# A two-layer transformer kernel: keys and queries of the first attention evicted once and split by GpSimd in SBUF, maxima 12 steps ahead

## The chip, the cores and the metric

The program runs on the 8 cores of one Trainium2 chip. Each core works by itself: it gets one of the 2 batch entries whole, with its own quarter of the tokens put first, and writes that quarter of the output. The metric is the device time of the slowest core, in microseconds (us).

## The reference

Two layers, each with half a feed-forward block, attention, and half a feed-forward block again, all added to x. What matters here is the attention of the first layer, on 2048 tokens of 128 channels in each of 2 batch entries, and the feed-forward block before and behind it. In outline:

```python
# x: layer-normed. S = 4 interleaved groups of 512 tokens, H = 16 heads of d = 8
qkv = x @ w_qkv + b_qkv
qkv = _skiparse_1d_single(qkv, S)
q, k, v = (to_heads(t) for t in jnp.split(qkv, 3, axis=-1))
scores = jnp.einsum('bhqd,bhkd->bhqk', q, k) * scale
probs = jax.nn.softmax(scores, axis=-1)
out = jnp.einsum('bhqk,bhkd->bhqd', probs, v)
# heads joined, groups put back in order, then
return out @ w_o + b_o

# the feed-forward block: for each of 8 experts, hidden 128, inner 512
h = jax.nn.silu(x @ wg) * (x @ wu)
acc = acc + h @ wd
```

The second layer has 16 experts of width 64 with 2 chosen for each token, and attention of 8 heads of 64 with one shared key and value head. All is float32. The kernel multiplies in float16 pieces: a value is split into a high part and a low part, and three products (high x high, high x low, low x high) stand for one.

## The kernel before

**Steps.** `layer0_pe`, `layer0_act`, `layer0_pool` and `layer0_dve` run on TensorE, ScalarE, GpSimd and VectorE. Each is one loop over steps n, and in each step an engine issues its instructions in the order of the code. The engines are tied by semaphores alone. A step of the feed-forward block (256 of them, for the first block and the third, in groups of 512 tokens) is: three matmuls of gate (`L313`, `L314`, `L315` are the three products of `split3`), three of up, ScalarE's tanh or silu (`SG`), VectorE's products (the gated product `SG`, `L698`, where tanh is used, then `H32`), ScalarE's cast to the high part (`HH`), GpSimd's subtraction for the low part (`HL`, 128x512), and, four steps later, three matmuls of down. The gate matmuls of a step wait until VectorE's `SG` product of the step before has read their bank.

**Attention in the steps.** The first attention is laid over the feed-forward steps. Its own count is a = n - 67. There are 16 units u, each of 4 heads of one group of 512 tokens, and a unit takes UT = 8 steps. `unit_at(a, ahead)` gives the unit and its place in the 8 steps for an item that runs `ahead` steps before the scores. In each step:

- the scores of one pair of heads and 128 keys (two matmuls of 32 rows, `L1433`), then ScalarE's exp of 128x1024 (`P32`, `L1527`);
- the same products the other way round, of a unit `MLEAD0` steps ahead (`L1439`), from which VectorE takes the maxima (`MX`, `L1570`, 128x1024 to 128x2);
- in four of eight steps, the products with V (`L1451`, 4 column groups in float32).

At fixed places t in the unit (a mod 8): t=1 keys of the unit two units ahead (first half of the step) and its queries (end of the step); t=2 the turning of the finished outputs (`L1472`), their division (`RC`, `AO`), and the values; t=3 the scaling of the maxima into `MT` (`L1577`); t=4 their turning and their addition to the queries (`L1614`); t=5 to 0 the products with V. Every fourth unit, t=3 to t=0 also hold the closing of a group and its layer norm.

**Splitting keys and queries.** The weights are laid out so that the 128 output rows hold each head's 8 channels three times (and one row for the maximum). One copy must hold the low part and the others the high part, so that one 32-row matmul adds the three products. `PART` has a 1 in the rows of the low part. ScalarE writes `LO0` = float16 of PART x (PSUM + bias), the high part in those rows and 0 elsewhere; VectorE then reads PSUM again and writes PSUM + bias - `LO0` as float16 into `KA0` or `QA`.

**The shared bank.** Keys, queries, values, V products, turned outputs and more use one PSUM bank, `C_BANK`, one after the other. `claim_c(pe, freed, value)` makes TensorE wait for the semaphore that the user before named, then notes its own. Keys name `klo`, queries `qlo`: VectorE's subtraction.

```python
        def pair_heads(t):
            return (2, 3) if t % 2 else (0, 1)
```

## Time and profile before

| | |
|---|---|
| median of 3 runs | 1154.03 us (1153.73 to 1265.66) |
| the profiled execution | 1153.35 us, span of its slowest core 1151.6 us (the cores: 1146.7 to 1151.6) |
| busy over the span | TensorE 981.9 us, VectorE 873.9, ScalarE 658.4, GpSimd 556.4 |
| ScalarE in an attention step | tanh 0.60 us (`L633`), exp 1.02 (`L1527`), cast 0.62 (`L642`) |
| ScalarE, key and query evictions | 16 of 0.786 us, 16 of 0.782 |
| VectorE, key and query splits | 16 of 0.75 us each |

Only the run of 1265.66 is far from the others. The span runs from the first to the last instruction of a core; the device time has 1.75 us around it. Busy times of engines overlap, and matmuls are pipelined: a matmul of 512 columns is recorded as 0.38 us, while its successor starts 0.215 us after it.

### The profile page before, as it was taken

To read this page: it belongs to the slowest core of one execution; us is meant where nothing else is said; L and a number is where in the kernel's file an instruction comes from. 1 tells how busy PE (TensorE), PEld (TensorE's weight loads), DVE (VectorE), ACT (ScalarE), POOL (GpSimd) and SP (SyncE) were. 2 spreads that over 40 slices of the span, in tenths; PEclk is the share of its full clock that TensorE was granted. 3 is DMA by queue.
4 is the path that set the end of the run, shared out by engine and by line. 5 is a ranking of instruction groups with operands and counts; after the bars stand their busy time and mean duration, and the time that the engine had idled before them with its cause. 6 is when DMAs were issued, how large, how long until landed. Compare 5 with 4: busy or idle time off the path is not lost. (4 is left out here: it accounts for less than half of the span.)

```text
span 1151.6 us, 17439 instructions; the slowest of 8 cores (1146.7 to 1151.6 us)
## 1 busy us (share of the span) xinstructions
PE 981.9 (85%) x6022; PEld 420.0 (36%) x6022; DVE 873.9 (76%) x1561; ACT 658.4 (57%) x1102; POOL 556.4 (48%) x608
## 2 busy tenths in 40 slices
PE   5898998899889988899899999989776578889846
PEld 1443333333333332333233444434332144555522
DVE  5879688777887778777975565666689779899746
ACT  4664546566666665666567655545443167767823
POOL 3778643333333324333334474758454156666833
PEclk9999999999999999999999999999988689999967
DMA  9300000000000000000000000000000000000000
GB/s 247 94 11 1 1 1 1 1 1 1 1 1 1 1 1 1 1 1 1 1 1 1 1 1 1 1 1 1 1 1 1 0 1 2 1 1 1 2 0 10
DMA packets 16072, 11.44 MB, mean 10 GB/s; under 512 B 4176, under 2 KB 13296, under 8 KB 15984
## 3 DMA queue, kind: packets, MB, share of 16 engines
q1 hardware_dynamic: 15984, 10.33, 3.4%
q8 instruction: 48, 0.79, 0.3%
q14 instruction: 40, 0.33, 0.1%
HBM read 10.06 MB, written 0.26 MB: 9 GB/s over the span
## 5 line engine op out<-in xcount | busy, mean ns | idle before, releaser
L669 POOL TENSOR_TENSOR HL<-H,HH 128x512 f16<-128x512 f32 x256 | 298.0, 1168 | 373.9 <-ACT HH L642 373.8
L1570 DVE TENSOR_REDUCE MX<-PS 128x2 f32<-128x1024 f32 x128 | 156.5, 1222 | 61.1 <-PE PS L1439 60.4
L642 ACT CAST HH<-H 128x512 f16<-128x512 f32 x256 | 158.7, 620 | 17.6 <-DVE H L708 17.4
L633 ACT ACTIVATE SG<-PS 128x512 f32<-128x512 f32 x127 | 75.9, 597 | 152.2 <-PE PS L315 151.8
L708 DVE SCALAR_TENSOR_TENSOR H<-SG,PS 128x512 f32<-128x512 f32 x129 | 87.7, 682 | 79.3 <-PE PS L315 46.8
L1317 POOL TENSOR_TENSOR PL<-P,PH 128x512 f16<-128x512 f32 x96 | 116.8, 1235 | 58.5 <-ACT PH L1295 55.0
L630 ACT ACTIVATE SG<-PS 128x512 f32<-128x512 f32 x129 | 77.1, 598 | 115.9 <-PE PS L315 115.5
L1527 ACT ACTIVATE P<-PS 128x1024 f32<-128x1024 f32 x128 | 130.7, 1021 | 0.0
L313 PE MATMUL PS<-XTH,WG 128*128 128x512 f16 x256 | 98.7, 386 | 18.7 <-DVE SG L698 13.7
L313 PE MATMUL PS<-XTH,WU 128*128 128x512 f16 x256 | 99.0, 387 | 3.7 <-DVE H L708 3.5
L313 PE MATMUL PS<-HH,WD 128*128 128x512 f16 x256 | 97.4, 380 | 5.6 <-POOL HL L669 5.5
L1290 ACT ACTIVATE P<-PS 128x512 f32<-128x512 f32 x128 | 77.0, 604 | 40.7 <-PE PS L1228 38.6
L314 PE MATMUL PS<-XTL,WG 128*128 128x512 f16 x256 | 98.0, 383 | 0.0
L315 PE MATMUL PS<-XTH,WG 128*128 128x512 f16 x256 | 98.0, 383 | 0.0
L315 PE MATMUL PS<-XTH,WU 128*128 128x512 f16 x256 | 97.9, 382 | 0.0
L314 PE MATMUL PS<-XTL,WU 128*128 128x512 f16 x256 | 97.8, 382 | 0.0
L314 PE MATMUL PS<-HL,WD 128*128 128x512 f16 x256 | 97.3, 380 | 0.0
L315 PE MATMUL PS<-HH,WD 128*128 128x512 f16 x256 | 97.3, 380 | 0.0
L698 DVE SCALAR_TENSOR_TENSOR SG<-SG,PS 128x512 f32<-128x512 f32 x127 | 86.2, 679 | 13.1 <-ACT SG L633 13.1
L712 DVE TENSOR_TENSOR H<-SG,PS 128x512 f32<-128x512 f32 x127 | 86.8, 684 | 9.1 <-PE PS L315 5.7
L1165 DVE TENSOR_REDUCE MX<-PS 128x1 f32<-128x512 f32 x128 | 84.6, 681 | 3.9 <-PE PS L1157 3.3
L1157 PE MATMUL PS<-KA,Q 128*128 128x512 f16 x128 | 51.6, 410 | 30.1 <-DVE MX L1165 26.9
(255 smaller groups left out, 2017.7 us busy)
## 6 DMA issues: line engine op xcount, KB each, us to landing
WST<-in_L_ffn_Wg SPq DMA_DIRECT2D x8, 256.0 KB, 5.4
WST<-in_L_ffn_Wu SPq DMA_DIRECT2D x8, 256.0 KB, 5.7
WST<-in_L_ffn_Wd SPq DMA_DIRECT2D x8, 256.0 KB, 6.9
X<-in_L_attn_x SPq DMA_DIRECT2D x4, 256.0 KB, 7.0
RMD<-in_L_ffn_down_proj SPq DMA_DIRECT2D x1, 512.0 KB, 9.0
RWQ<-in_L_attn_Wq SPq DMA_DIRECT2D x1, 256.0 KB, 3.9
RWO<-in_L_attn_Wo SPq DMA_DIRECT2D x1, 256.0 KB, 4.5
out<-X SPq DMA_DIRECT2D x1, 256.0 KB, 2.3
```

The lines of the kernel that those rows point to most:

```text
L313: nc.tensor.matmul(out, w[0], x[0], start=start, stop=False, **kw)
L314: nc.tensor.matmul(out, w[0], x[1], start=False, stop=False, **kw)
L315: return nc.tensor.matmul(out, w[1], x[0], start=False, stop=stop, **kw)
L642: nc.scalar.copy(HH[:, m % 4, :], H32[:, m % 4, :]).then_inc(s["hi"], 1)
L669: nc.gpsimd.tensor_tensor(HL[:, m % 4, :], H32[:, m % 4, :], HH[:, m % 4, :], ALU.subtract).then_inc(s["h"], 1)
L698: nc.vector.scalar_tensor_tensor(out=SG[:, n % 2, :], in0=SG[:, n % 2, :], scalar=1.0, in1=PS[:, ffn_bank(n, 0), :], op0=ALU.add, op1=ALU. ...
L708: nc.vector.scalar_tensor_tensor(out=H32[:, n % 4, :], in0=SG[:, n % 2, :], scalar=2.0, in1=PS[:, ffn_bank(n, 1), :], op0=ALU.mult, op1=AL ...
L712: nc.vector.tensor_tensor(H32[:, n % 4, :], SG[:, n % 2, :], PS[:, ffn_bank(n, 1), :], ALU.mult).then_inc(s["prod"], 1)
L1165: nc.vector.reduce_max(MX1[:, u % 4, i * NG + kc:i * NG + kc + 1], PS[:, M_BANK + t % 2, :], AX.X)\
L1317: nc.gpsimd.tensor_tensor(PL[:, st % RP, :], P1[:, st % 4, :], PH[:, st % RP, :], ALU.subtract).then_inc(s["plp"], 1)
L1527: nc.scalar.activation(P32[:, slot:slot + 2, :], PS[:, S0_BANK:S0_BANK + 2, :], ACT.Exp, scale=float(D0) ** -0.5).then_inc(s["p32"], 1)
L1570: nc.vector.reduce_max(MX[:, mu % 2, first:first + TG + 1:TG], PS[:, M0_BANK:M0_BANK + 2, :], AX.X)\
```

## The change

- ScalarE evicts keys and queries once, with the bias and no scale column, as float32 into a new SBUF buffer `KQ32`, and signals `kev` or `qev`. `claim_c` now names these.
- GpSimd makes `LO0` (a multiplication by the column `PART`, float16 out) and then `KA0` or `QA` (a subtraction of 128x512) from `KQ32`: keys in the step t=1 behind that step's `HL`, queries in the step t=2 ahead of that step's `HL`. VectorE's two splits go, and so do the scaled biases `BQL` and `BKL`.
- `MLEAD0` is 12 instead of 13, the maxima take `pair_heads(pos + 1)`, and the first of a unit waits for `klo` as well as `qlo`.

```diff
--- before.py
+++ after.py
@@ -104,8 +104,6 @@
         NB = sb("NB", [P, 1])
         ID32 = sb("ID32", [P, P])
         ID16 = sb("ID16", [P, P], F16)
-        BQL = sb("BQL", [P, H0 // HPU])
-        BKL = sb("BKL", [P, H0 // HPU])
         MASK4 = sb("MASK4", [P, HPU, 4])
         PART = sb("PART", [P, 4])
         SEL = sb("SEL", [P, PAIRS, 2, I1], F16)
@@ -187,6 +185,7 @@
         MT = sb("MT", [P, TG, P], F16, only0)
         KA0 = sb("KA0", [P, 4, GT], F16, only0)
         LO0 = sb("LO0", [P, 2, GT], F16, only0)
+        KQ32 = sb("KQ32", [P, 2, GT], F32, only0)
         V0 = sb("V0", [P, 4, TG, HPU, 32], F32, only0)
         only0.close()
         P1 = sb("P1", [P, 4, GT], F32, only1)
@@ -363,7 +362,7 @@
 
 
         PIECES_AT, BEFORE_ATT = 30, 51
-        DERIVED = 6
+        DERIVED = 4
 
         def constants_dve(v, n):
 
@@ -388,9 +387,6 @@
                 nc.vector.tensor_scalar(BDR[:, :], BDR[:, :], ALPHA, None, ALU.mult).then_inc(c["derived"], 1)
                 nc.vector.reduce_sum(PART[:, :], MASK4[:, :, :].rearrange("p j r -> p r j"), AX.X)\
                     .then_inc(c["derived"], 1)
-                v.wait_ge(c["derived"], DERIVED - 2)
-                nc.vector.tensor_scalar(BQL[:, :], BQ0[:, :], PART[:, 2:3], None, ALU.mult).then_inc(c["derived"], 1)
-                nc.vector.tensor_scalar(BKL[:, :], BK0[:, :], PART[:, 1:2], None, ALU.mult).then_inc(c["derived"], 1)
             if n == PIECES_AT + len(pieces) - 1:
                 v.wait_ge(c["derived"], DERIVED)
             if 0 <= n - PIECES_AT < len(pieces):
@@ -441,7 +437,7 @@
 
         U0 = NG * (H0 // HPU)
         UT = 8
-        MLEAD0, VLAG0, PRING = 13, 5, 6
+        MLEAD0, VLAG0, PRING = 12, 5, 6
         A0 = dict(k=1, q=1, otr=2, v=2, m_nm=3, mt=4)
         C0 = dict(turn=3, project=4, bias=5, stats=5, apply=7, tr=11)
 
@@ -661,6 +657,7 @@
                 g = early_norm(n, "stats")
                 if g is not None:
                     norm_rstd(pool, 0, g)
+                att0_queries_pool(pool, sa, n - ATT_AT)
                 m = n - 1
                 if 0 <= m < FFN_N:
                     pool.wait_ge(s["hi"], m + 1)
@@ -668,6 +665,7 @@
                         pool.wait_ge(s["down"], m - 3)
                     nc.gpsimd.tensor_tensor(HL[:, m % 4, :], H32[:, m % 4, :], HH[:, m % 4, :],
                                             ALU.subtract).then_inc(s["h"], 1)
+                att0_keys_pool(pool, sa, n - ATT_AT)
                 constants_pool(pool, n)
                 for e, a in expert_piece(n, 1):
                     if a == 2:
@@ -1420,6 +1418,7 @@
             mu, pos = unit_at(a, MLEAD0)
             if mu is not None:
                 if pos == 0:
+                    pe.wait_ge(s["klo"], mu + 1)
                     pe.wait_ge(s["qlo"], mu + 1)
                 if mu or pos:
                     pe.wait_ge(s["mx"], mu * UT + pos)
@@ -1434,7 +1433,7 @@
                                             QA[hd, u % 4, :], start=True, stop=True)
                 last.then_inc(s["st"], 1)
             if mu is not None:
-                for b, j in enumerate(pair_heads(pos)):
+                for b, j in enumerate(pair_heads(pos + 1)):
                     hd, i = slice(32 * j, 32 * j + 32), pos // 2
                     last = nc.tensor.matmul(PS[:, M0_BANK + b, :], QA[hd, mu % 4, i * P:(i + 1) * P],
                                             KA0[hd, mu % 4, :], start=True, stop=True)
@@ -1461,7 +1460,7 @@
                     pe.wait_ge(c["wlo"], len(pieces))
                     pe.wait_ge(c["one"], 1)
                     pe.wait_ge(c["idn"], 2)
-                claim_c(pe, s["klo"], u + 1)
+                claim_c(pe, s["kev"], u + 1)
                 split3(PS[:, C_BANK, :], [w[:, u % HEADGROUPS, :, :, :].rearrange("p j r d -> p (j r d)") for w in WK0],
                        xt(1, u // HEADGROUPS)).then_inc(s["kp"], 1)
             u, t = unit_at(a, -UT)
@@ -1495,7 +1494,7 @@
 
             u, t = unit_at(a, 2 * UT)
             if u is not None and t == A0["q"]:
-                claim_c(pe, s["qlo"], u + 1)
+                claim_c(pe, s["qev"], u + 1)
                 split3(PS[:, C_BANK, :], [w[:, u % HEADGROUPS, :, :, :].rearrange("p j r d -> p (j r d)") for w in WQ0],
                        xt(1, u // HEADGROUPS)).then_inc(s["qp"], 1)
             if u is not None and t == A0["v"]:
@@ -1538,9 +1537,11 @@
             u, t = unit_at(a, 2 * UT)
             if u is not None and t == A0["k"]:
                 act.wait_ge(s["kp"], u + 1)
+                if u:
+                    act.wait_ge(s["klo"], u)
                 hg = u % HEADGROUPS
-                nc.scalar.activation(LO0[:, 0, :], PS[:, C_BANK, :], ACT.Identity, bias=BKL[:, hg:hg + 1],
-                                     scale=PART[:, 1:2]).then_inc(s["khi"], 1)
+                nc.scalar.activation(KQ32[:, 0, :], PS[:, C_BANK, :], ACT.Identity, bias=BK0[:, hg:hg + 1],
+                                     scale=1.0).then_inc(s["kev"], 1)
             g = att0_closing(a, "turn")
             if g is not None:
                 act.wait_ge(s["aot"], g + 1)
@@ -1556,16 +1557,44 @@
             u, t = unit_at(a, 2 * UT)
             if u is not None and t == A0["q"]:
                 act.wait_ge(s["qp"], u + 1)
+                if u:
+                    act.wait_ge(s["qlo"], u)
                 hg = u % HEADGROUPS
-                nc.scalar.activation(LO0[:, 1, :], PS[:, C_BANK, :], ACT.Identity, bias=BQL[:, hg:hg + 1],
-                                     scale=PART[:, 2:3]).then_inc(s["qhi"], 1)
+                nc.scalar.activation(KQ32[:, 1, :], PS[:, C_BANK, :], ACT.Identity, bias=BQ0[:, hg:hg + 1],
+                                     scale=1.0).then_inc(s["qev"], 1)
+
+        def att0_keys_pool(pool, s, a):
+
+            u, t = unit_at(a, 2 * UT)
+            if u is not None and t == A0["k"]:
+                pool.wait_ge(s["kev"], u + 1)
+                nc.gpsimd.tensor_scalar(LO0[:, 0, :], KQ32[:, 0, :], PART[:, 1:2], None, ALU.mult)\
+                    .then_inc(s["khi"], 1)
+                pool.wait_ge(s["khi"], u + 1)
+                if u >= 4:
+                    pool.wait_ge(s["st"], (u - 3) * UT)
+                nc.gpsimd.tensor_tensor(KA0[:, u % 4, :], KQ32[:, 0, :], LO0[:, 0, :], ALU.subtract)\
+                    .then_inc(s["klo"], 1)
+
+        def att0_queries_pool(pool, s, a):
+
+            u, t = unit_at(a, 2 * UT)
+            if u is not None and t == A0["q"] + 1:
+                pool.wait_ge(s["qev"], u + 1)
+                nc.gpsimd.tensor_scalar(LO0[:, 1, :], KQ32[:, 1, :], PART[:, 2:3], None, ALU.mult)\
+                    .then_inc(s["qhi"], 1)
+                pool.wait_ge(s["qhi"], u + 1)
+                if u >= 4:
+                    pool.wait_ge(s["st"], (u - 3) * UT)
+                nc.gpsimd.tensor_tensor(QA[:, u % 4, :], KQ32[:, 1, :], LO0[:, 1, :], ALU.subtract)\
+                    .then_inc(s["qlo"], 1)
 
         def att0_pairs_dve(v, s, a):
 
             mu, pos = unit_at(a, MLEAD0)
             if mu is not None:
                 v.wait_ge(s["sm"], mu * UT + pos + 1)
-                i, j = pos // 2, pair_heads(pos)[0]
+                i, j = pos // 2, pair_heads(pos + 1)[0]
                 first = j * TG + i
                 nc.vector.reduce_max(MX[:, mu % 2, first:first + TG + 1:TG], PS[:, M0_BANK:M0_BANK + 2, :], AX.X)\
                     .then_inc(s["mx"], 1)
@@ -1580,13 +1609,6 @@
 
         def att0_first_dve(v, s, a):
 
-            u, t = unit_at(a, 2 * UT)
-            if u is not None and t == A0["k"]:
-                v.wait_ge(s["khi"], u + 1)
-                hg = u % HEADGROUPS
-                nc.vector.scalar_tensor_tensor(
-                    out=KA0[:, u % 4, :], in0=PS[:, C_BANK, :], scalar=BK0[:, hg:hg + 1],
-                    in1=LO0[:, 0, :], op0=ALU.add, op1=ALU.subtract).then_inc(s["klo"], 1)
             u, t = unit_at(a, -UT)
             if u is not None and t == A0["otr"]:
                 hg = u % HEADGROUPS
@@ -1617,12 +1639,6 @@
         def att0_second_dve(v, s, a):
 
             u, t = unit_at(a, 2 * UT)
-            if u is not None and t == A0["q"]:
-                v.wait_ge(s["qhi"], u + 1)
-                hg = u % HEADGROUPS
-                nc.vector.scalar_tensor_tensor(
-                    out=QA[:, u % 4, :], in0=PS[:, C_BANK, :], scalar=BQ0[:, hg:hg + 1],
-                    in1=LO0[:, 1, :], op0=ALU.add, op1=ALU.subtract).then_inc(s["qlo"], 1)
             if u is not None and t == A0["v"]:
                 v.wait_ge(s["vp"], u + 1)
                 if u >= 4:
@@ -1657,7 +1673,7 @@
         moe_s = sems("moe", "gate up uc silu gb b prod hi h down yt ft x lg lgs t8 dl i8 ifl th w12 sa sc "
                             "s16h s16 st s2")
         kv_s = sems("kv", "kp khi kfree vp vhi vfree")
-        att_s = [sems("att0", "kp khi klo qp qhi qlo vp vf sm mx nm mt mrow st p32 av oev otr rc post aot aohi aolo "
+        att_s = [sems("att0", "kp kev khi klo qp qev qhi qlo vp vf sm mx nm mt mrow st p32 av oev otr rc post aot aohi aolo "
                       "wo x"),
                  sems("att1", "qp qhi qlo sm mx mr nm mt mrow st p32 pha phv plp plv av oev rc post aot aohi aolo wo "
                       "xb ostat oagg ovar orstd on")]
```

## Rows read from the trace of the kernel before

**Rows 1.** Busy us of each engine in a stretch, TensorE's clock, DMA.

```profile
400.00:500.00 100.00, 88.66 (x560) 31.69 (x559) 82.62 (x137) 60.78 (x93) 33.76 (x33) 1.00 0.00 1
```

**Rows 2.** Waits, 180 to 600 us: who for whom, us, times, longest.

```profile
PE PS L313 <- DVE SG L698: 13.2, 23, 1.2
...
PE PS L313 <- DVE KA L1587: 10.3, 14, 1.3
...
PE PS L1472 <- DVE QA L1623: 10.1, 13, 0.8
```

**Rows 3.** Timeline, one step (t=6): start us, us, engine, line, operation.

```profile
405.04 0.39 PE L1433 MATMUL PS<-QA,KA 32*128 32x512 f16 x2
...
405.05 0.39 PE L1439 MATMUL PS<-KA,QA 32*128 32x512 f16 x2
...
405.37 1.06 PE L1451 MATMUL PS<-P,V 128*32 128x512 f32 x8
```

**Rows 4.** Timeline of a step t=1, columns as above.

```profile
414.41 0.38 PE L313 MATMUL PS<-XTH,WG 128*128 128x512 f16 x1
...
416.66 0.79 ACT L1542 ACTIVATE LO<-PS,BKL,PART 128x512 f16<-128x512 f32 x1
...
417.48 0.75 DVE L1587 SCALAR_TENSOR_TENSOR KA<-PS,BK,LO 128x512 f16<-128x512 f32 x1
...
418.03 1.16 POOL L669 TENSOR_TENSOR HL<-H,HH 128x512 f16<-128x512 f32 x1 [2.40 <-ACT HH L642]
...
418.29 0.39 PE L313 MATMUL PS<-XTH,WQ 128*128 128x512 f16 x1 [0.69 <-DVE KA L1587]
...
418.94 0.38 PE L313 MATMUL PS<-XTH,WG 128*128 128x512 f16 x1
```

**Rows 5.** Timeline of the step t=2 behind it.

```profile
419.14 0.78 ACT L1560 ACTIVATE LO<-PS,BQL,PART 128x512 f16<-128x512 f32 x1 [1.20 <-PE PS L315]
...
420.86 0.63 PE L1472 MATMUL PS<-ID,OS 128*128 128x128 f32 x4 [0.78 <-DVE QA L1623]
...
422.35 0.25 DVE L1596 RECIPROCAL RC<-PS 128x16 f32<-128x16 f32 x1
...
422.64 0.29 DVE L1600 TENSOR_TENSOR AO<-PS,RC 128x128 f32<-128x128 f32 x1
...
422.99 0.19 PE L313 MATMUL PS<-WV,XTH 128*128 128x32 f16 x1 [0.21 <-DVE AO L1600]
...
423.30 0.38 PE L313 MATMUL PS<-XTH,WG 128*128 128x512 f16 x1
```

**Rows 6.** Timeline of steps a=114 (the last maxima) and a=115.

```profile
602.13 0.39 PE L313 MATMUL PS<-XTH,WG 128*128 128x512 f16 x1 [0.55 <-DVE SG L698]
...
605.23 0.39 PE L313 MATMUL PS<-XTH,WG 128*128 128x512 f16 x1
...
605.38 0.29 DVE L1600 TENSOR_TENSOR AO<-PS,RC 128x128 f32<-128x128 f32 x1
...
607.62 0.38 PE L313 MATMUL PS<-XTH,WG 128*128 128x512 f16 x1
```

**Rows 7.** ScalarE group, whole span: count, busy us, mean ns, idle before.

```profile
L971 ACT ACTIVATE SGM<-PS,BGA 128x512 f32<-128x512 f32 x40 | 27.6, 690 | 4.1 <-PE PS L315 3.7
```

**Rows 8.** GpSimd groups, whole span, columns as above.

```profile
L813 POOL TENSOR_SCALAR SA<-IOTA,IF,W 128x16 f32<-128x16 f32 x40 | 16.7, 437 | 0.2 <-issue 0.2
...
L262 POOL TENSOR_SCALAR VEf<-MVf 128x4 f32<-128x4 f32 x12 | 2.8, 233 | 0.1
```

**Rows 9.** Timeline of a step t=3 on VectorE.

```profile
424.51 1.23 DVE L1570 TENSOR_REDUCE MX<-PS 128x2 f32<-128x1024 f32 x1 [0.73 <-PE PS L1439]
...
425.65 0.20 DVE L1577 TENSOR_SCALAR MT<-MX 128x16 f16<-128x16 f32 x1
```

**Rows 10.** Timeline, the query matmuls of the second and third unit.

```profile
157.59 0.39 PE L313 MATMUL PS<-XTH,WQ 128*128 128x512 f16 x1 [0.36 <-DVE KA L1587]
...
180.90 0.39 PE L313 MATMUL PS<-XTH,WQ 128*128 128x512 f16 x1 [1.33 <-DVE KA L1587]
```

## The prediction

> **What bounds the kernel now.** I read the stretch table first. Between 400 and 500 us, the middle of the first attention, TensorE is busy 89%, VectorE 83%, ScalarE 61%, GpSimd 34% at the full clock [rows 1]. TensorE is the engine to follow, VectorE is close behind, and GpSimd has 66 us of every 100 free. The table of waits, taken for TensorE from 180 to 600 us, then says what TensorE stands still for: VectorE's second half of the key split (10.3 us, 14 times), VectorE's second half of the query split (10.1 us, 13 times), and the gated product of the step before (13.2 us, 23 times) [rows 2]. The first two are the one PSUM bank, C_BANK, that keys, queries, turned outputs and values share: the next user may not start before VectorE has read it. Only then did I read the timeline of one unit. Call t the place in the unit of 8 steps (a mod 8). Keys and queries are made at t=1, the outputs turned and values made at t=2. The gate matmuls that open each step start at 414.41, 418.94 and 423.30: the step t=1 takes 4.53 us, t=2 takes 4.36 [rows 4, 5]. I measured all gate-to-gate distances in this way: 13 of the 14 units that make keys and queries while scores run have these two lengths to 0.02 us; the other one is the first, below.
>
> **The maxima's pair and lead.** Before, the lead is 13: the maxima's place has the other parity than the scores', so they already take the other pair of heads. With lead 12 the parity is the same, and pair_heads(pos + 1) restores the other pair. Nothing is gained for TensorE: two score and two maximum matmuls of 0.39 us each start within 0.01 us of each other and the next ones start 0.32 us later [rows 3], so all four already overlap. What the lead costs is two things. First, the step that follows the last maximum: the scaling into MT (t=3) now waits for the reduction just ahead of it on VectorE instead of one a step old. Today it starts at 425.65, 0.09 before the reduction ends at 425.74 [rows 9]; where VectorE waits for itself, between reciprocal and product, the gap is +0.04 (422.60 to 422.64) [rows 5]. So +0.13 us, on the path, since the gated product behind it releases the next gate: 14 units, 1.8 us. Bounds 0 and 0.3 a unit. Second, the last unit's maxima end one step later: that step is 2.39 us without maxima (605.23 to 607.62) [rows 6] and about 3.3 with them (the 3.10 of the step ahead of it, 602.13 to 605.23 [rows 6], and the small scaling), +0.9; the first step with maxima falls away, -0.4 (the overlapped four take 0.3 to 0.4 [rows 3]). Net +0.5.
>
> **Step t=1.** Its matmuls are five groups of three at 0.65 us (418.29 to 418.94 is one group [rows 4]) and 0.43 for scores and maxima: 3.68 us, so 0.85 of the 4.53 is the wait of the query matmuls for the key split, which ended at 418.23 [rows 4]. After the change they wait only for ScalarE's eviction. Today it starts at 416.66 and takes 0.79 [rows 4]; an eviction of the same size with a bias column and a constant scale takes 0.69 [rows 7], and that is the new form. End 417.35, plus 0.06 to wake TensorE (418.23 to 418.29), 417.41: TensorE comes at 417.44. The stall is gone with 0.03 to spare; at 0.79 it would be 0.1. Nothing else is late: the gated product of t=1 is done at 417.45 (VectorE then starts the key split, 417.48), and the next gate can't start before 418.09. **-0.85 us.**
>
> **Step t=2.** The turning of the outputs waits for the query split: it starts at 420.86, 1.92 after its gate [rows 5]. Its own place is 1.08 after the gate (0.65 and 0.43). The query eviction, today 0.85 behind the start of the query matmuls (419.14 against 418.29 [rows 4, 5]), then starts at 418.29 and ends at 418.98, and TensorE asks at 419.17: no stall. But another wait comes late next: the value matmuls need the bank after VectorE's AO product, which stands behind the reduction and the gated product. The step a=114, at the end of the stage, has the turning and no query split, and shows this chain undisturbed: gate 602.13, AO product ends 605.67 [rows 6], 3.54 after the gate. Values start 0.06 behind it (422.93 to 422.99) and take 0.31 to the next gate (423.30) [rows 5]: 3.54 + 0.06 + 0.31 = 3.91 us against 4.36. **-0.45 us**, where the stall removed was 0.8: TensorE's own work of this step is only 3.17, and 0.74 of waiting comes back for AO.
>
> **GpSimd.** It gets, for each of keys and queries, a multiplication and a subtraction of 128x512. The subtraction has the form of HL, 1.16 us [rows 4]. The multiplication has no row of its size. By size the nearest is 1.16 (two inputs instead of one); by kind the nearest are 0.23 us for 4 elements and 0.44 for 16 with two operations and two columns [rows 8], whose slope, 17 ns an element, would give 9 us. I take 1.2, since the small ones are mostly a fixed cost, and keep 0.3 and 9 as bounds. With 0.1 for each wait on itself, a split is 2.5 us. HL of this step starts 3.6 us after the gate of t=1 (418.03 [rows 4]) and ends at 4.8; keys are ready at 7.3, queries at 9.8. The first maxima of this unit now come at t=4: 3.68 + 3.91 + 3.29 + 0.7 = 11.6 us after that gate. So 1.8 us cover it; with lead 13 they would come at 8.3, 1.5 us too soon, which is what the later lead pays for. Queued behind the query split is the next HL, some 2.5 us late. Its down matmuls come four steps after its gate, and VectorE's product four steps on waits for it too: three steps of over 3 us, so this stays hidden; GpSimd then goes from 34% to about 50%. Without this cover each us would cost a us a unit. The Trainium skill speaks against this move: "GPSIMD Engine Reference", section 4.1 Engine selection, gives elementwise work on a tile to VectorE, as two-input operations are about twice as slow on GpSimd. The trace agrees in part (1.16 for HL against 0.75 for VectorE's split [rows 4], 1.5 times), but the rule prices the engine's time, not the path. Section 3.1 of that page has 769 ns for 512 elements in a tight one-input loop; by it, as an estimate, the splits would be 0.9 us shorter in sum and the predicted time the same.
>
> **VectorE and ScalarE.** VectorE loses two splits of 0.75 a unit, 24 us in all, worth nothing beyond the two steps above: the other steps hold its reduction and products as before. ScalarE's t=1 holds tanh 0.60, exp 1.02 and cast 0.62 (the table of the profile before) and two evictions of 0.69, 3.6 us by records that overlap by 0.1 each, in 3.68: it fits, closely. The two tiny products of the biases fall away off the path.
>
> **The first units.** The second unit's keys (157.59) wait 0.36 idle, 0.5 in starts: -0.5. The third's (180.90), behind a table load of ScalarE, wait 1.33 idle, 1.5 in starts [rows 10]; ScalarE's eviction is late there, so about 0.9 goes, and 0.45 in the step behind it. The first unit's keys stand behind memsets and gain nothing.
>
> **The sum.** 13 x (0.85 + 0.45) = 16.9; the third unit 1.35; the second 0.5; less 1.8 and 0.5: 16.4 us. The steps behind the attention are the same in number and order, so it is carried to the end. The profiled execution took 1153.35 us (span 1151.6), 0.7 under the median of 1154.03. 1153.35 - 16.4 = 1137.0 (span 1135), a median near 1137.5; I say 1137. About 2% (23 us) is what a measurement of this kernel can tell from no change, so this is within it.
>
> **Rivals.** (1) GpSimd's multiplication is slow, and the maxima wait for it: slower. The cover of 1.8 us is used up when a multiplication takes more than 2.1 us; each us beyond costs 2 us in 15 units, and the kernel is 2% slower than before from 3.4 us on. At the 9 us of the slope, (9 - 2.1) x 2 x 15 = 207 us, 1344. For it: small GpSimd rows with columns are dear. Against: HL reads two inputs of 512 in 1.16. 5%. (2) The gain is partly given back: ScalarE's eviction ends 0.1 to 0.4 late in t=1 as its queue is full, or the splits reach the maxima by 0.3 late; 0.3 to 0.7 us x 14 is 4 to 10 us, 1141 to 1147. 14%. (3) The wait for AO at t=2 doesn't come back, as VectorE, with less queued, is done sooner: t=2 is 3.17, 13 x 0.74 = 9.6 more, 1127. Against: in step a=114 VectorE also had nothing of the split, and AO was still at 3.54. 7%. (4) The change does nothing to TensorE's time, since each step is bound by the loop gate, reduction, gated product, next gate (3.10 us [rows 6]) or by something that the waits hide: 1150 to 1155. Against: t=1 and t=2 are far above 3.10. 4%. My forecast, 1133 to 1141, 70%.
>
> **The numbers.** The range takes in the forecast, nearly all of the case of gains given back, and part of the third: 1129 to 1147, some 83%. Faster by over 2% is under 1131: the third case and a little of the forecast's edge, 9%. Slower is the first case and some disorder, 6%. The rest, 85%, is within 2%.
>
> **What would show it.** Right: gate-to-gate 3.7 at t=1, 3.9 at t=2, 3.3 at t=3; key evictions of 0.69; TensorE's waits for the key and query splits gone, a wait for AO of about 0.7 us 13 times in their place; GpSimd at 50%; VectorE's busy time 24 us less. Wrong: waits of the maximum matmuls for GpSimd, or of the down matmuls for HL; a multiplication over 2 us; VectorE or GpSimd rows getting longer where they run side by side, which no row here shows.

## The result, and the profile after

The changed kernel takes 1139.22 us in the median of 4 runs (1136.65 to 1139.88), the kernel before 1154.28; the ratio is 0.9867, 95% interval 0.9847 to 0.9886, so 15 us or 1.3% faster. The forecast was 1137. Some executions of these programs are disturbed, with the cores of one or both dies at a lower clock and 2 to 10% longer; every figure and every trace here is of undisturbed executions or, for three of the experiments, of a core of an undisturbed die.

The profiled execution of the changed kernel took 1139.88 us, 1138.2 in its slowest core (1132.4 to 1138.2; the median of the cores is 1134.9, against 1149.1 before). Busy times over its span, the first part of its page:

```profile
PE 978.2 (86%) x6022; PEld 420.6 (37%) x6022; DVE 856.2 (75%) x1527; ACT 655.1 (58%) x1102; POOL 641.4 (56%) x672
```

The same stretch as in [rows 1], the columns as there:

```profile
400.00:500.00 100.00, 91.81 (x577) 33.75 (x575) 80.66 (x133) 64.09 (x99) 52.27 (x47) 1.00 0.00 1
```

TensorE is a little fuller, GpSimd went from 34 to 52 us of each 100, VectorE lost 17.7 us over the whole span. TensorE's waits, 180 to 590 us, against [rows 2]:

```profile
PE PS L312 <- DVE SG L696: 16.4, 26, 1.2
PE PS L312 <- DVE AO L1622: 7.4, 13, 0.6
```

The same wait of the value matmuls in the kernel before, 180 to 600 us:

```profile
PE PS L313 <- DVE AO L1600: 2.7, 13, 0.2
```

The waits for the key and query splits (10.3 and 10.1 us) are gone. The wait for the AO product, which was there already with 0.21 us each time, has grown to 0.57 us, 13 times, and the one for the gated product grew by 3 us. The steps t=1 and t=2 of one unit, which answer to [rows 4, 5]:

```profile
404.46 0.38 PE L312 MATMUL PS<-XTH,WG 128*128 128x512 f16 x1
...
406.70 0.69 ACT L1543 ACTIVATE KQ<-PS,BK 128x512 f32<-128x512 f32 x1
...
407.48 0.38 PE L312 MATMUL PS<-XTH,WQ 128*128 128x512 f16 x1
...
408.13 0.38 PE L312 MATMUL PS<-XTH,WG 128*128 128x512 f16 x1
...
408.33 0.69 ACT L1563 ACTIVATE KQ<-PS,BQ 128x512 f32<-128x512 f32 x1 [0.43 <-PE PS L314]
...
409.19 0.66 PE L1471 MATMUL PS<-ID,OS 128*128 128x128 f32 x4
...
411.36 0.29 DVE L1622 TENSOR_TENSOR AO<-PS,RC 128x128 f32<-128x128 f32 x1
...
411.71 0.19 PE L312 MATMUL PS<-WV,XTH 128*128 128x32 f16 x1 [0.56 <-DVE AO L1622]
...
412.03 0.38 PE L312 MATMUL PS<-XTH,WG 128*128 128x512 f16 x1
```

Read the gates: 404.46, 408.13, 412.03, so 3.67 and 3.90 us where there were 4.53 and 4.36. The query matmuls follow the step's work without idle time, and the turning at 409.19 too. The value matmuls then wait until the AO product ends at 411.65. GpSimd's new groups (busy us, mean ns, idle before) are:

```profile
L1571 POOL TENSOR_SCALAR LO<-KQ,PART 128x512 f16<-128x512 f32 x16 | 25.1, 1568 | 0.0
L1584 POOL TENSOR_SCALAR LO<-KQ,PART 128x512 f16<-128x512 f32 x16 | 25.0, 1562 | 0.0
L1589 POOL TENSOR_TENSOR QA<-KQ,LO 128x512 f16<-128x512 f32 x16 | 18.5, 1156 | 1.3
```

The multiplication with one input is dearer than the subtraction with two: 1.57 against 1.16 us.

**Step by step.** Gate-to-gate distances of both traces, subtracted (before, after, difference in us):

```
                                         before   after    sum
t=1, 13 units                            4.53     3.67     -11.2
t=2, 13 units                            4.36     3.90      -6.0
t=3, 13 units (4.26 -> 4.43 in three)    3.16     3.35      +2.4
third unit (a=1, 2)                      9.53     8.20      -1.3
a=3                                      3.18     4.17      +1.0
second unit: a=-7 / a=-4                 4.20/2.80 3.66/3.19 -0.15
first unit: a=-15 to a=-12              14.28    13.65      -0.6
a=115                                    2.39     3.31      +0.9
all of the attention                                       -15.0
```

The slowest cores of the two executions are different ones and differ by 13.4 us. Outside the attention two stretches differ between them: the loading at the start took 0.9 us less, and what stands behind the last gate matmul, most of it the second layer, took 341.1 us instead of 338.7. That stretch takes 341.1 to 341.3 us on four of the eight cores after the change and 338.0 to 339.1 on the other four; before, it takes 338.4 to 339.0 on all eight. It is 341.4 on one core of the kernel with the lead alone (lead_alone) and at most 339.2 on all eight with the keys alone (keys_only). What decides between the two lengths is open; it can move the slowest core by over 2 us. By the median core the gain is 14.2 us.

### The profile page after: what moved, and what is told of

The parts are those of the page before. It is cut to its first block and busy times, and to the rows that moved or that the text cites. A ratio compares the mean times of both kernels' runs of the same rounds, so it can differ in the third digit from the quotient of the medians.

```text
span 1138.2 us, 17539 instructions; the slowest of 8 cores (1132.4 to 1138.2 us)
## 1 busy us (share of the span) xinstructions
PE 978.2 (86%) x6022; PEld 420.6 (37%) x6022; DVE 856.2 (75%) x1527; ACT 655.1 (58%) x1102; POOL 641.4 (56%) x672
```

## The experiments

Step lengths in us of all kernels, read like the above; t=3 in plain units, in the units that turn a group there (a=35, 67, 99), and at a=3; behind them the duration of the small scaling into MT.

```
                     t=1   t=2   t=3 plain  turning  a=3   MT           median us
before               4.53  4.36  3.16       4.26     3.18  0.19         1154
changed              3.67  3.90  3.35       4.43     4.17  0.25         1139.2
lead_alone           4.53  4.36  3.30       4.39     3.31  0.20         1155.7
same_pair            3.88  4.07  4.08       5.17     4.00  0.81         1166.9
lead13               3.67  3.90  5.2-6.5    7.0      7.09  0.19         1181.4
vector_busy          3.67  3.90  3.35       4.45     4.18  0.26         1138.4
keys_only            3.67  4.35  3.30       4.39     3.30  0.20         1143.5
vector_splits_sbuf   3.67  5.14  3.3-4.5    4.4-5.0  3.31  0.20         1158.1
scale_on_scalar      3.67  3.90  3.09       4.18     3.10  0.28 ScalarE 1136.6
scale_late           3.67  3.90  3.09       4.18     3.10  0.20-0.84    1136.4
values_t3            3.67  3.10  4.15       6.1      5.59  1.04         1150.4
scale_as_reduce      3.67  3.09  3.31       5.25     4.72  0.22         1133.5
both                 3.67  3.09  3.10       5.04     4.52  0.29 ScalarE 1132.4
best                 3.67  3.09/3.90  3.10  4.18     3.10  0.28 ScalarE 1129.9
```

### lead_alone: the lead and the pair, nothing else

```diff
-        MLEAD0, VLAG0, PRING = 13, 5, 6
+        MLEAD0, VLAG0, PRING = 12, 5, 6
-                for b, j in enumerate(pair_heads(pos)):
+                for b, j in enumerate(pair_heads(pos + 1)):
 ... # the same pair in VectorE's reduction
```

> The kernel before with only the maxima's lead of 12 and their pair turned; keys and queries are split by VectorE as before. Theory (the lead is a pure cost, and part of what the changed kernel pays at t=3 is the shared access of VectorE and GpSimd to SBUF): steps t=3 get 0.12 to 0.15 us longer (3.16 to 3.30), not the 0.18 of the changed kernel; the scaling into MT takes 0.19 to 0.20 us again instead of 0.25 to 0.28; step a=115 gets 0.9 longer; t=1 and t=2 stay 4.53 and 4.36; in sum +2 to +3 us, 1156 to 1157. Rival (the later lead or the turned pair brings some of the gain): below 1153.

1155.7 us, ratio to before 1.0014 (95% interval 0.9991 to 1.0036, written in brackets below): +1.5, within the error. The steps say it better: t=3 +0.14 us, a=115 +0.9, t=1 and t=2 untouched, the scaling 0.20. So VectorE's wait on itself is 0.14, and in the changed kernel 0.05 more of t=3 came from GpSimd's presence (the scaling took 0.25). The first step with maxima falls away, which saves 0.43 us (12.79 instead of 13.22 in the first unit, on cores whose step a=-15 takes 6.23 in both). The lead is a pure cost, as forecast.

### same_pair: what the turned pair is worth

```diff
 # of the changed kernel
-                for b, j in enumerate(pair_heads(pos + 1)):
+                for b, j in enumerate(pair_heads(pos)):
 ... # the same pair in VectorE's reduction
```

> The changed kernel with the maxima on the same pair of heads as the scores of the step (lead 12). Theory (the two pairs overlap in TensorE only since they use different rows of it): every step that holds both gets about 0.2 us longer, by one matmul of 512 columns, 115 steps, +23 us: 1160 to 1164. Rival (the four matmuls overlap however they are paired, so the turned pair is idle ornament): same as the changed kernel, 1138 to 1140.

1166.9 us, ratio to before 1.0109 [1.0086, 1.0132]; 27.7 above the changed kernel, a few more than the theory gave. Steps bound by TensorE or by the loop got 0.17 to 0.21 longer: the maximum matmuls now start 0.23 us behind the score matmuls of the step, where in the changed kernel they start together. But t=3 got 0.73 longer. VectorE's and GpSimd's rows of one such step, and the next gate:

```profile
397.18 1.16 POOL L1589 TENSOR_TENSOR QA<-KQ,LO 128x512 f16<-128x512 f32 x1
397.44 1.23 DVE L1599 TENSOR_REDUCE MX<-PS 128x2 f32<-128x1024 f32 x1 [0.91 <-PE PS L1438]
398.30 2.27 POOL L666 TENSOR_TENSOR HL<-H,HH 128x512 f16<-128x512 f32 x2
398.70 0.81 DVE L1606 TENSOR_SCALAR MT<-MX 128x16 f16<-128x16 f32 x1
...
400.13 0.39 PE L312 MATMUL PS<-XTH,WG 128*128 128x512 f16 x1 [1.33 <-DVE SG L696]
```

The scaling of 16 numbers takes 0.81 us. It starts 0.2 later than in the changed kernel, and so meets GpSimd's next instruction from near its start: it ends at 399.51, about when the first HL (from 398.30, 1.16 long) ends. As an estimate, (0.73 - 0.17) x 13 = 7 of the 28 us come from this scaling, and the lost overlap is the rest.

### lead13: the cover taken away

```diff
 # of the changed kernel
-        MLEAD0, VLAG0, PRING = 12, 5, 6
+        MLEAD0, VLAG0, PRING = 13, 5, 6
-                for b, j in enumerate(pair_heads(pos + 1)):
+                for b, j in enumerate(pair_heads(pos)):
 ... # the same pair in VectorE's reduction
```

> The changed kernel with the lead of 13 again. Queries are split 10.2 us after the gate of t=1, and the first maxima are then asked for at 8.3. Theory (the lead is needed as cover for GpSimd): TensorE waits about 1.9 us for the query split in each t=3, t=3 is 5.1 instead of 3.34 us, 14 times and somewhat more in the first units: +24 to +28 us, 1163 to 1167, slower than the kernel before. Rival (the wait is hidden in VectorE's loop of that step): at most +5 us, 1144.

1181.4 us, ratio 1.0235 [1.0205, 1.0265]: slower than before, and by 15 us more than I expected. One t=3:

```profile
409.61 1.15 POOL L1589 TENSOR_TENSOR QA<-KQ,LO 128x512 f16<-128x512 f32 x1
...
410.86 0.61 PE L1432 MATMUL PS<-QA,KA 32*128 32x512 f16 x2 [1.96 <-issue]
```

The matmuls start 0.10 us after GpSimd's query split has ended (410.76). The wait is 1.96 us, as reckoned, and three of the steps t=3 are 5.18 to 5.20, as reckoned. But the matmuls behind the wait last 0.61 instead of 0.39 us: TensorE's granted clock had fallen to its lower level, 1.2 GHz, while it stood still (at 410.67), and in most units t=3 is then longer than the wait explains (5.7 to 6.5). The mean granted clock is 0.946 against 0.961. What a stall costs is here up to 1.3 us more than its length.

### vector_busy: VectorE's load given back, the bank left free

```diff
 # of the changed kernel, at both places where a split stood
+                nc.vector.reduce_max(DUM[:, i:i + 1], DUMIN[:, :], AX.X)
```

> The changed kernel with one reduction of 128x576 in SBUF, about 0.75 us, put on VectorE at each place where a split stood, 32 in all; nothing waits for them. It leaves out nothing. It gives VectorE's 24 us back as load without touching the bank. Theory (the gain of t=1 is the bank's release, VectorE's load there is off the path): t=1 stays 3.67; t=2 gets 0.3 longer, since the second one ends 5.2 us after the gate of t=1 and the reduction of t=2 could start at 4.9: +4 to +5 us, 1143 to 1144. Rival (the gain is VectorE's relief): t=1 gets 0.7 longer and most of the 15 us are lost, 1150 to 1154.

1138.4 us (one run; single cores of three more at 1134 to 1139): the same as the changed kernel, and every step from a=3 on to 0.02 us; the first unit is 0.6 to 0.7 us longer. VectorE's 24 us are worth nothing by themselves; the gain of t=1 is the bank's. My +0.3 at t=2 didn't come:

```profile
407.50 0.74 DVE L1615 TENSOR_REDUCE DUM<-DUMIN 128x1 f32<-128x576 f32 x1
408.07 1.16 POOL L669 TENSOR_TENSOR HL<-H,HH 128x512 f16<-128x512 f32 x1 [2.30 <-ACT HH L641]
408.16 0.68 DVE L713 TENSOR_TENSOR H<-SG,PS 128x512 f32<-128x512 f32 x1
408.76 0.74 DVE L1615 TENSOR_REDUCE DUM<-DUMIN 128x1 f32<-128x576 f32 x1
...
409.44 1.23 DVE L1602 TENSOR_REDUCE MX<-PS 128x2 f32<-128x1024 f32 x1
```

VectorE's records overlap by about 0.1 each, which I had not taken off, so the reduction of t=2 still starts in time. Note that the reductions from SBUF keep their 0.74 us beside HL.

### keys_only: each split by itself

```diff
 # of the changed kernel: queries as before the change
-                claim_c(pe, s["qev"], u + 1)
+                claim_c(pe, s["qlo"], u + 1)
 ...
+                    out=QA[:, u % 4, :], in0=PS[:, C_BANK, :], scalar=BQ0[:, hg:hg + 1],
+                    in1=LO0[:, 1, :], op0=ALU.add, op1=ALU.subtract).then_inc(s["qlo"], 1)
```

> The changed kernel with GpSimd splitting the keys alone; queries are evicted and split by ScalarE and VectorE from PSUM, as before. Theory (each split frees its own step: keys t=1, queries t=2): t=1 stays 3.67 us, t=2 is 4.36 again, t=3 3.29 with a scaling of 0.20, since GpSimd is then done early; +0.46 x 14 - 0.05 x 13 - 1 in the first units, against the changed kernel: 1143 to 1146. Rival (the two splits work through VectorE's load as a whole): both steps change by half.

1143.5 us, ratio 0.9908 [0.9880, 0.9937]; t=1 3.67, t=2 4.35, t=3 3.30, all as expected. The keys' split alone brings t=1 whole, the queries' t=2 whole.

### vector_splits_sbuf: the early release, with VectorE still splitting

```diff
 # of the changed kernel, on VectorE at the old places instead of GpSimd
+                nc.vector.tensor_scalar(LO0[:, 0, :], KQ32[:, 0, :], PART[:, 1:2], None, ALU.mult)\
+                    .then_inc(s["khi"], 1)
+                v.wait_ge(s["khi"], u + 1)
+                nc.vector.tensor_tensor(KA0[:, u % 4, :], KQ32[:, 0, :], LO0[:, 0, :], ALU.subtract)\
+                    .then_inc(s["klo"], 1)
 ... # and the same for the queries
```

> The changed kernel with the same one eviction by ScalarE into SBUF and the same early release of the bank, but VectorE does the multiplication and the subtraction there, at the places where its splits stood. Theory (the bank's release takes away TensorE's stall, but only an engine off the loop may do the split): t=1 is 3.67 to 3.8, t=2 about 5.2, since VectorE is not done with the query split before some 6.2 us after the gate of t=1 and the reduction of t=2 comes late: +1.3 x 14 against the changed kernel less some 2 in the first units, 1152 to 1157, no better than before. Rival (the bank is all): 1138 to 1141.

1158.1 us, ratio 1.0033 [1.0019, 1.0047]: no better than before. Steps t=1 are 3.67, so the bank's release works here too. But the query split now pushes the reduction of t=2:

```profile
364.13 0.69 DVE L1627 TENSOR_TENSOR QA<-KQ,LO 128x512 f16<-128x512 f32 x1
364.74 1.22 DVE L1571 TENSOR_REDUCE MX<-PS 128x2 f32<-128x1024 f32 x1
...
367.10 0.19 PE L312 MATMUL PS<-WV,XTH 128*128 128x32 f16 x1 [1.81 <-DVE AO L1602]
```

TensorE waits 1.81 us for AO, t=2 is 5.14. So both halves of the change are needed: an early release, and a splitter outside VectorE's loop. A small part of the 5.14 has another cause. VectorE and GpSimd hold each other up in these steps:

```profile
361.58 0.49 DVE L1587 TENSOR_SCALAR LO<-KQ,PART 128x512 f16<-128x512 f32 x1
362.10 0.69 DVE L1590 TENSOR_TENSOR KA<-KQ,LO 128x512 f16<-128x512 f32 x1
362.13 1.68 POOL L665 TENSOR_TENSOR HL<-H,HH 128x512 f16<-128x512 f32 x1 [2.31 <-ACT HH L638]
...
363.31 0.79 DVE L1624 TENSOR_SCALAR LO<-KQ,PART 128x512 f16<-128x512 f32 x1
```

HL starts 0.03 behind VectorE's subtraction and takes 1.68 us instead of 1.16; the multiplication of the queries starts while HL still runs and takes 0.79 instead of 0.49. By an estimate from these two durations t=2 would be 5.14 - 0.30 = 4.84 without that, still longer than the 4.36 of the kernel before. The steps t=3 are up to 4.5 as the clock fell behind several of these waits.

### scale_on_scalar and scale_late: the cost at t=3 taken away

```diff
 # of the changed kernel; scale_late: the same place on VectorE, behind its products
 def att0_second_act(act, s, a):
+                act.wait_ge(s["mx"], (u + 1) * UT)
...
+                nc.scalar.mul(MT[:, :, 3 * D0:P:32].rearrange("p i j -> p j i"),
+                              MX[:, u % 2, :].rearrange("p (a b) -> p a b", b=TG),
+                              -1.0 / MSC).then_inc(s["nm"], 1)
```

> The changed kernel with the scaling of the maxima into MT on ScalarE, at the end of its step t=3, instead of on VectorE between the reduction and the gated product. Theory (t=3 pays for VectorE's wait on itself, and for SBUF shared with GpSimd): t=3 is 3.10 instead of 3.34 in 10 units and 0.24 less in the others, the step a=3 3.1 instead of 4.17; 4 to 5 us in sum: 1134 to 1136. Rival (the wait moves to ScalarE, whose cast of the hidden product comes late, or t=4 waits for the scaling): 1138 to 1141.

> The changed kernel with the scaling into MT still on VectorE, but behind the step's products instead of ahead of the gated product. Theory: t=3 is 3.10 as with ScalarE, since nothing of the loop is behind it; where GpSimd is then at HL the scaling is drawn out to 0.8 us or more, which shows in its own duration and costs little, as the next reduction waits for TensorE anyway: 1135 to 1138. Rival (its place alone decides its duration, no other engine): 0.20 us as before, same time.

1136.6 us (ratio 0.9848 [0.9825, 0.9870]) and 1136.4: t=3 is 3.09 in both, a=3 is 3.10 instead of 4.17. On ScalarE the scaling is 0.28 us in every unit; on VectorE, behind the products, 0.20 in 7 of the 16 units and 0.48 to 0.99 in the others. Its duration there depends on where GpSimd is. That place is not free: in four units the turning of `MT` at t=4 then comes late, a=4 takes 3.92 instead of 3.10 and a=44, 76 and 108 take 4.73 instead of 4.19. The attention steps are 483.3 us in sum, against 480.8 with ScalarE and 485.3 in the changed kernel, so the equal device times do not show that the two moves are worth the same.

### values_t3, both, scale_as_reduce, best: what t=2 waits for, moved

```diff
 # of the changed kernel (values_t3)
-        A0 = dict(k=1, q=1, otr=2, v=2, m_nm=3, mt=4)
+        A0 = dict(k=1, q=1, otr=2, v=3, m_nm=3, mt=4)
```

> The changed kernel with the value matmuls and their eviction at t=3 instead of t=2. Theory (after the change t=2 is held by the wait of the values for VectorE's AO product, 0.74 us, and t=3 is held by VectorE's loop, in which TensorE has 0.7 us free): t=2 is 3.10, t=3 stays 3.34 and 4.43 in the four closing units: -0.80 x 13, 1128 to 1130. Rival (the stall moves along with the values to t=3, or VectorE's eviction of the values there delays the reduction of t=4): 1136 to 1140.

1150.4 us, ratio 0.9965 [0.9949, 0.9981]: my theory gave 1129. Half of it held, t=2 is 3.10. But t=3 went from 3.35 to 4.15:

```profile
361.40 1.23 DVE L1599 TENSOR_REDUCE MX<-PS 128x2 f32<-128x1024 f32 x1 [0.20 <-PE PS L1438]
...
362.49 1.16 POOL L1589 TENSOR_TENSOR QA<-KQ,LO 128x512 f16<-128x512 f32 x1
...
362.66 1.04 DVE L1606 TENSOR_SCALAR MT<-MX 128x16 f16<-128x16 f32 x1
...
363.59 0.68 DVE L696 SCALAR_TENSOR_TENSOR SG<-SG,PS 128x512 f32<-128x512 f32 x1
```

With t=2 shorter, the small scaling starts 0.17 behind the start of GpSimd's subtraction (362.49), not 0.96 behind it as in the changed kernel, and ends with it (363.70 against 363.65). If that is the cause, taking the scaling off VectorE must bring the whole forecast:

> The changed kernel with both: the scaling into MT on ScalarE, and the values at t=3. Theory (the values' move alone failed since it put VectorE's small scaling beside GpSimd's subtraction, which blocks it in SBUF; with the scaling on ScalarE that is gone): t=2 is 3.10, t=3 is 3.10 instead of 4.15, the maxima at t=4 come 0.3 us after the query split is ready: -0.8 x 13 - 0.24 x 13 - 1 against the changed kernel, 1124 to 1127, faster than before by 2.5%. Rival (the values at t=3 are themselves the trouble, by VectorE's eviction of them ahead of the next reduction): t=3 near 4, 1146 to 1150.

1132.4 us, ratio 0.9817 [0.9801, 0.9833]. Plain units have 3.09 and 3.10. The last 6 us to the expectation stay behind since the values also wait in the units with a turning or norm at t=3 (5.04 instead of 4.18, 4.02 instead of 3.09 at a=43, 75 and 107, 4.52 instead of 3.10 at a=3). Is it the place that GpSimd blocks, or the kind of instruction? The scaling replaced by a reduction over an axis of length 1, same tiles, same place, same moment:

```diff
 # of values_t3
-                nc.vector.memset(BK0[:, :], MSC).then_inc(c["pad"], 1)
+                nc.vector.memset(BK0[:, :], -1.0).then_inc(c["pad"], 1)
-                nc.vector.tensor_scalar(MT[...], MX[...], -1.0 / MSC, None, ALU.mult)
+                nc.vector.reduce_max(MT[...], MX[...], AX.X)
```

> The kernel with the values at t=3, where VectorE's scaling into MT took 1.04 us beside GpSimd's subtraction. The scaling (a multiplication by a constant, a tensor_scalar of 16 float32 from SBUF) is replaced by a reduction over an axis of length 1 at the same place, of the same tiles; the factor goes into the constant row of the keys, -1 instead of 64, so nothing is left out. Theory (what GpSimd blocks is the form of the operation, not its place nor its access to SBUF: the reduction of 128x576 from SBUF ran 0.74 us long beside HL): it takes 0.2 us or less, t=3 is 3.3 instead of 4.15, 1135 to 1138. Rival (any VectorE instruction reading SBUF there waits for GpSimd's subtraction): about 1 us again, 1149 to 1151.

1133.5 us, ratio 0.9827 [0.9810, 0.9844], 17 us from one small instruction: about 0.85 us in each of 14 steps t=3 makes 12 of them. In values_t3 TensorE's granted clock also fell to its lower level three to five times between 180 and 600 us on every core, where TensorE waits up to 2.3 us; here it did not fall on any. GpSimd's subtraction and the reduction of the unit at a=11:

```profile
212.60 1.16 POOL L1589 TENSOR_TENSOR QA<-KQ,LO 128x512 f16<-128x512 f32 x1
...
212.76 0.22 DVE L1606 TENSOR_REDUCE MT<-MX 128x16 f16<-128x16 f32 x1
```

It starts 0.16 after the subtraction, as the scaling did (0.17), reads and writes the same places, and takes 0.22 instead of 1.04. It is the kind of instruction. Last, the values at t=3 only where t=3 has room, at t=2 elsewhere, with the scaling on ScalarE:

```diff
+        def values_at(u):
+            return 3 if u % 4 in (0, 1) else 2
```

> The scaling on ScalarE, and the values at t=3 only in the units (first two of four) whose t=3 holds no turning or norm, else at t=2. Theory: t=2 is 3.10 and t=3 3.10 in those, 3.90 and 3.10 or 4.18 in the others; the 0.9 that the values cost at t=3 in six units and the 1.4 at a=3 are gone against the kernel with both: 1130 to 1132. Rival (those steps are long for another reason): same as with both, 1132 to 1133.

1129.9 us, ratio 0.9795 [0.9778, 0.9812], as expected: the fastest, 24 us under the kernel before and 9 under the changed one.

## Why the prediction held, and where it missed

- **What bounds the kernel, and the bank.** Held. t=1: -0.85 forecast, -0.86 measured; shown to be the bank's release by vector_busy (load back, bank free: 3.67) and vector_splits_sbuf (VectorE still splits, bank free: 3.67). ScalarE's eviction, 0.69 us for 0.79, is shorter in both; no run separates its share, by the sum forecast at most 0.07.
- **t=2, with the stall that comes back.** Held: 3.91 forecast, 3.90 measured. The wait for AO was forecast at about 0.7 us and is 0.57 in its record, 13 times; it was 0.21 before, so 0.36 us came back and not 0.74. The chain for it came from the one step of the trace before that ran without a query split [rows 6].
- **Lead and pair.** The pair gains nothing, as said; it is what keeps 28 us (same_pair). VectorE's wait on itself is 0.14 (lead_alone) against 0.13, the last unit's step +0.92 against +0.9, the step that falls away -0.43 against -0.4.
- **VectorE's busy time.** Forecast 24 us less, measured 17.7. Its records summed are 22.9 us less; the two splits overlapped their neighbours, which busy time counts once, and the scaling got 2 us longer. It changed nothing in the sum.
- **GpSimd.** The multiplication was taken at 1.2 us and is 1.57; the splits ended 10.2 us after the gate of t=1 instead of 9.8. The cover of 11.6 still held in all units with scores. It did not hold in the first two units, where steps are short: TensorE waited 1.4 and 0.5 us for the query split. The first of these:

```profile
140.15 1.16 POOL L1589 TENSOR_TENSOR QA<-KQ,LO 128x512 f16<-128x512 f32 x1
...
141.45 0.39 PE L1438 MATMUL PS<-KA,QA 32*128 32x512 f16 x2 [1.42 <-POOL QA L1589]
```

I had counted the first unit as nothing but the 0.4 of the step that falls away. The table has -0.6, by the luck of the two cores: these four steps take 13.2 us on four cores and 14.3 on the other four before, and 13.65 or 13.85 after. Where the key and query step is the shorter one, it went from 6.23 to 5.61 and the wait of 1.4 us came on top; over all cores the first unit is unchanged. The second came out at -0.15 instead of -0.5.

- **The term that was mis-sized: the scaling at t=3.** Forecast 14 x 0.13 = 1.8 us, measured 3.4: 0.18 in each of 13 units and 1.0 at a=3. The step that failed is the term of 0.13 a unit, taken from VectorE's wait on itself alone, with the statement that no row shows VectorE's or GpSimd's rows getting longer side by side. Here is a=3 after the change:

```profile
184.46 1.16 POOL L1589 TENSOR_TENSOR QA<-KQ,LO 128x512 f16<-128x512 f32 x1
184.60 1.07 DVE L1606 TENSOR_SCALAR MT<-MX 128x16 f16<-128x16 f32 x1
...
185.56 0.67 DVE L696 SCALAR_TENSOR_TENSOR SG<-SG,PS 128x512 f32<-128x512 f32 x1
```

And the trace before had such a row, one among 16, which a look at the longest rather than the median duration (0.19) of the group would have found:

```profile
162.95 1.15 POOL L669 TENSOR_TENSOR HL<-H,HH 128x512 f16<-128x512 f32 x1 [1.49 <-ACT HH L642]
163.24 0.93 DVE L1577 TENSOR_SCALAR MT<-MX 128x16 f16<-128x16 f32 x1
```

The same trace has HL at 1.61 us instead of 1.16 three times in the attention (at 315.88, 436.89 and 557.89), each while VectorE adds two SBUF operands of 128x512.

- **The sum.** 16.4 forecast, 15.0 in the steps; the scaling is 1.6 us of the difference and the second unit 0.4, against small gains elsewhere. The time of the slowest core is a weaker test of the sum than the steps, as the cores of one execution differ by up to 6 us, 3 of them behind the last gate. The rivals: GpSimd's multiplication is slower than taken, but far from the 3.4 us at which it would have decided; nothing was given back at t=1; the wait for AO did come back.

## What to carry to other kernels

A shared PSUM bank is free when the last reader of PSUM is done, so evicting once and finishing the work in SBUF on an engine with room shortens exactly the steps that waited for the bank; the saving is what remains after asking, for each such step, what is late next. The slower engine needs cover in steps (here one more step of lead), and a step in which the work is undisturbed, somewhere in the trace, gives the new length better than a sum does. When work moves to GpSimd, list VectorE's `tensor_scalar` instructions that touch only SBUF and its two-input ones with both inputs in SBUF, if they run at the same time: even the smallest can last as long as GpSimd's instruction. If it stands in a loop, move it to ScalarE or give it another form.

## What the runs showed of the hardware

**VectorE blocked by GpSimd, by kind of instruction.** A `tensor_scalar` of 128x16 from SBUF to SBUF takes 0.20 us, 0.25 to 0.28 when GpSimd's 128x512 subtraction is near its end, 0.81 to 1.20 when it meets one early, and then ends with it to 0.1 us. Reductions from SBUF at the same moment take their own time (0.22 for 16 elements, 0.74 for 576), as do products with one operand in PSUM (0.68). The Trainium skill has this as a rule: "SBUF — State Buffer", section Who interferes with whom, says that VectorE in a mode that uses both of its port pairs and GpSimd lock each other out for a whole instruction, that `tensor_scalar` can be in such a mode, and that `tensor_reduce` on trn2 never is. The runs agree that `tensor_scalar` is held up and `tensor_reduce` is not; no record shows which mode an instruction ran in. I had not applied it to so short an instruction.

**It goes both ways, and a subtraction can do it too.** In vector_splits_sbuf VectorE's subtraction of 128x512 with both inputs in SBUF takes 0.69 us and makes GpSimd's HL, started 0.03 behind it, 1.68 instead of 1.16, in 15 of 16 units. In the one unit where HL started first, HL takes 1.15 and the subtraction 1.66:

```profile
135.55 1.15 POOL L665 TENSOR_TENSOR HL<-H,HH 128x512 f16<-128x512 f32 x1 [3.75 <-ACT HH L638]
135.59 1.66 DVE L1590 TENSOR_TENSOR KA<-KQ,LO 128x512 f16<-128x512 f32 x1
```

**A stall can lower TensorE's clock.** With waits of 1.96 us in each t=3 (lead13), the matmuls behind 11 of 14 ran at the lower level (0.61 us instead of 0.39), and the steps were up to 1.3 us longer than the wait explains; the mean granted clock fell from 0.961 to 0.946. Behind the waits of 1.81 us in vector_splits_sbuf matmuls of 0.54 us stand too, and the mean is 0.953 to 0.956. With the waits of at most 1.3 us before [rows 2] and 1.2 after, the granted clock stayed at its upper level between 180 and 590 us.

**GpSimd's multiplication by a column** costs 1.57 us for 128x512 with one input, more than its subtraction with two (1.16). VectorE does the same multiplication in 0.49 (vector_splits_sbuf). The Trainium skill, "GPSIMD Engine Reference", section 4.1 Engine selection, calls one-input operations roughly line-rate; this form, float32 in and float16 out, is not.
